# Adaptive layer norm with attention and a mixture of experts: gates floored on GpSimd, two attention transfers, new orders

## The edit

- The first modulation transfer takes three columns of wmod (shift, scale and gate of the attention part), the second the other three. The attention gate has a product of its own (`gate_a_column`), its bank is copied out by ScalarE.
- Both gates are floored on POOL, each by four operations on one column; before, VectorE did it for both at once.
- The attention weights come in two transfers: k and o from the SP queue, q, v and beta from the ACT queue.
- The rows of the norm's gain and shift are made and copied apart from the row of the expert gate.
- The router's three sums over the channels are one product of `mean_w` with 17 columns; the beta column is multiplied on VectorE beforehand.
- The biases of key, value and query are one step; all bias columns lie in one bank.
- The orders of all five engines' lists and the numbers of warm-up products change. The numbers of `keep_warm` add up to 87 before and 78 after.

The diff, cut to its core (declarations, renamed columns and semaphores left out):

```diff
-            attention_part = slice(0, GA * P)
-            rest = slice(GA * P, 6 * P)
+            attention_part = slice(0, (GA + 1) * P)
+            rest = slice((GA + 1) * P, 6 * P)
             sp.dma_start(x_tm[:, A.tok], x[:, A.tok]).then_inc(x_loaded[A.k], 16)
             sp.dma_start(wmod_sb[:, attention_part], wmod[:, attention_part]).then_inc(wmod_a_loaded, 16)
-            sp.dma_start(attn_in[:], attn).then_inc(attn_loaded, 16)
+            sp.dma_start(attn_in[:, 0:2 * P], attn[:, 0:2 * P]).then_inc(ko_loaded, 16)
             sp.dma_start(x_tm[:, B.tok], x[:, B.tok]).then_inc(x_loaded[B.k], 16)
...
+            def floor_gate(n):
+                at = slice(n, n + 1)
+                pool.wait_ge(raw_gate_done["ab"[n]], 1)
+                nc.gpsimd.tensor_scalar(half_sign[:, at], raw_gates[:, at], 0.0, -0.5, ALU.is_ge, ALU.add)\
+                    .then_inc(half_sign_done, 1)
+                pool.wait_ge(half_sign_done, n + 1)
+                nc.gpsimd.tensor_tensor(half_size[:, at], raw_gates[:, at], half_sign[:, at], ALU.mult)\
+                    .then_inc(half_size_done, 1)
+                pool.wait_ge(half_size_done, n + 1)
+                nc.gpsimd.tensor_scalar(twice_floor[:, at], half_size[:, at], GATE_FLOOR / 2, 4.0, ALU.max, ALU.mult)\
+                    .then_inc(twice_floor_done, 1)
+                pool.wait_ge(twice_floor_done, n + 1)
+                nc.gpsimd.tensor_tensor(gates[:, at], twice_floor[:, at], half_sign[:, at], ALU.mult)\
+                    .then_inc(gates_done, 1)
+
+            def gated_norm():
+                pool.wait_ge(gates_done, 1)
+                pool.wait_ge(small_loaded, 16)
+                nc.gpsimd.tensor_tensor(row_cols[:], small_sb[:, SMALL["ln_g"]:SMALL["ln_b"] + 1],
+                                        gates[:, 0:1].broadcast_to([P, 2]), ALU.mult).then_inc(row_cols_done, 1)
...
@@ -449,42 +490,48 @@
                                         ALU.add).then_inc(xb_done, 1)
 
 
+            negate_b_beta()
+            half_beta_bias()
             rstd("1", A)
+            floor_gate(0)
+            gated_norm()
             rstd("1", B)
+            floor_gate(1)
             add_shift(A)
             rstd("z", A)
             rstd("1", C)
             rstd("2", A)
+            split_w1(4)
+            split_w1(5)
+            split_w1(6)
+            split_w1(7)
+            add_shift(B)
+            rstd("z", B)
...
             act.dma_start(small_sb[:], small).then_inc(small_loaded, 16)
+            act.dma_start(attn_in[:, 2 * P:], attn[:, 2 * P:]).then_inc(attn_loaded, 16)
 
...
+            def keep_gate_a():
+                act.wait_ge(gate_a_ps_done, 1)
+                nc.scalar.activation(raw_gates[:, 0:1], ps1[:, 0:1], ACT.Copy).then_inc(raw_gate_done["a"], 1)
+
+            def keep_rows_a():
+                act.wait_ge(rows_a_ps_done, 1)
+                nc.scalar.activation(rows[:, 0:2].rearrange("p w c -> p (w c)"), ps1[:, P:3 * P], ACT.Copy)\
+                    .then_inc(rows_a_done, 1)
+
+            def keep_row_b():
+                act.wait_ge(row_b_ps_done, 1)
+                nc.scalar.activation(rows[:, GATE_B], up_ps[:, 2, 0:P], ACT.Copy).then_inc(row_b_done, 1)
...
 
 
+            keep_gate_a()
             repeat_beta()
             modulate_h(A)
             beta_root(A)
             vsum(A)
             beta(A)
             normalize("1", B)
-            copy_rows()
+            keep_rows_a()
+            keep_row_b()
             modulate_h(B)
+            round_w1(0)
             beta_root(B)
-            round_w1(0)
             vsum(B)
+            round_w1(1)
             beta(B)
+            round_w1(2)
             modulate_h2(A)
+            center_h2(A)
             round_h2(A)
+            gelu(A, 0, 0)
+            gelu(A, 0, 1)
             normalize("1", C)
-            gelu(A, 0, 0)
-            center_h2(A)
-            gelu(A, 0, 1)
             gelu(A, 1, 0)
-            round_w1(1)
-            round_w1(2)
             gelu(A, 1, 1)
             modulate_h(C)
             gelu(A, 2, 0)
             gelu(A, 2, 1)
+            gelu(A, 3, 0)
+            gelu(A, 3, 1)
+            narrow_vq()
...
             def modulation_b():
                 dve.wait_ge(mods_ps_done, 2)
-                nc.vector.tensor_scalar(scales[:, 1:2], ps2[:, CB:CB + 1], 1.0, None, ALU.add)
-                nc.vector.tensor_copy(mods[:, GA:], ps2[:, GA:GB + 1]).then_inc(mods_done, 1)
-
-
-            def sign_gates():
-                dve.wait_ge(mods_done, 2)
-                g = mods[:, GA:GB + 1:GB - GA]
-                nc.vector.tensor_scalar(sign[:], g, 0.0, 2.0, ALU.is_ge, ALU.mult).then_inc(sign_step, 1)
-                nc.vector.scalar_tensor_tensor(out=size[:], in0=g, scalar=-1.0, in1=g, op0=ALU.mult, op1=ALU.max)\
-                    .then_inc(size_done, 1)
-                dve.wait_ge(sign_step, 1)
-                nc.vector.tensor_scalar(sign[:], sign[:], -1.0, None, ALU.add).then_inc(sign_step, 1)
-
-            def floor_gates():
-                dve.wait_ge(sign_step, 2)
-                dve.wait_ge(size_done, 1)
-                nc.vector.scalar_tensor_tensor(out=gates[:], in0=size[:], scalar=GATE_FLOOR, in1=sign[:],
-                                               op0=ALU.max, op1=ALU.mult).then_inc(gates_done, 1)
-
-            def gated_gain():
-                dve.wait_ge(gates_done, 1)
-                nc.vector.tensor_scalar(row_cols[:], small_sb[:, SMALL["ln_g"]:SMALL["ln_b"] + 1], gates[:, 0:1], None,
-                                        ALU.mult).then_inc(row_cols_done, 1)
-
+                nc.vector.tensor_copy(raw_gates[:, 1:2], ps2[:, COLUMN[GB]:COLUMN[GB] + 1])\
+                    .then_inc(raw_gate_done["b"], 1)
...
                 dve.wait_ge(small_loaded, 16)
-                nc.vector.tensor_scalar(gate_gamma[:], small_sb[:, SMALL["gate"]:], col("gamma"), None, ALU.mult)\
+                nc.vector.tensor_scalar(gate_sums[:, E:2 * E], small_sb[:, SMALL["gate"]:], col("beta"), float(P),
+                                        ALU.mult, ALU.mult)
+                nc.vector.tensor_scalar(gate_gamma, small_sb[:, SMALL["gate"]:], col("gamma"), None, ALU.mult)\
                     .then_inc(gate_gamma_done, 1)
...
                 nc.vector.tensor_copy(gate_bias[:], ps2[:, 2 * E:3 * E])
-                nc.vector.tensor_tensor(shift_mid[:], mods[:, SB:SB + 1], ps2[:, 3 * E:3 * E + 1], ALU.subtract)\
+                nc.vector.tensor_tensor(shift_mid[:], shift_b, ps2[:, 3 * E:3 * E + 1], ALU.subtract)\
                     .then_inc(gate_done, 1)
 
 
             set_warm()
             stats("1", A)
-            negate_b_beta()
+            moments("1", A)
+            fold_gamma()
             silu_gate()
-            moments("1", A)
             silu()
             normalize("1", A)
             modulation_a()
+            sum_heads(0)
+            sum_heads(1)
+            repeat_heads(0)
+            repeat_heads(1)
+            shift_beta()
             narrow_beta_w()
-            sum_heads(0)
-            repeat_heads(0)
-            half_beta_bias()
-            shift_beta()
-            sum_heads(1)
-            repeat_heads(1)
-            shift_key_value()
+            shift_key_value_query()
             stats("1", B)
             moments("1", B)
             key_value(A)
+            modulation_b()
+            mean_part("1", B)
             scan(A)
-            modulation_b()
-            shift_query()
-            sign_gates()
-            mean_part("1", B)
-            floor_gates()
-            gated_gain()
+            shift_narrow()
             read_state(A)
             stats("1", C)
-            fold_gamma()
-            shift_narrow()
-            moments("1", C)
             stats("z", A)
             moments("z", A)
+            moments("1", C)
             center_z(A)
             residual_a(A)
             stats("2", A)
+            mean_part("1", C)
             moments("2", A)
             center_gate()
-            mean_part("1", C)
             normalize("2", A)
             key_value(B)
             scan(B)
             read_state(B)
+            low_h2(A)
             stats("z", B)
             moments("z", B)
+            read_routes(A)
             center_z(B)
+            router_mean_square(A)
             residual_a(B)
             stats("2", B)
-            read_routes(A)
             moments("2", B)
-            router_mean_square(A)
-            low_h2(A)
             router_variance(A)
             mean_part("2", B)
             scale_logits(A)
             shift_logits(A)
             sort_logits(A)
-            key_value(C)
             below_top(A)
             index_top(A)
-            scan(C)
-            read_state(C)
-            low_h2(B)
+            key_value(C)
             exp_denominator(A)
             exp_reciprocal(A)
-            read_routes(B)
-            stats("z", C)
             mark_top(A)
             exp_base(A)
```

(252 more changed lines are left out.)

124 lines of the change are left out of this document (52 added, 72 removed).

## The computation

```python
mod = (silu(c) @ wmod).reshape(8, 6, 1, -1)            # 8 entries, six columns of 128
sa, ca, ga, sb, cb, gb = (mod[:, n] for n in range(6))
ga = (2 * (ga >= 0) - 1) * maximum(abs(ga), 0.25)      # the gates, floored
gb = (2 * (gb >= 0) - 1) * maximum(abs(gb), 0.25)
h = layernorm(x) * (1 + ca) + sa
# attention: 16 heads of 8; q, k, v, beta from h; state = state * beta_t + k_t * sum(v_t),
# o_t = q_t * state summed; y = h + o @ Wo + b_o; then layernorm(y) * ln_g + ln_b
x = x + ga * attention(h)
h = layernorm(x) * (1 + cb) + sb
# router: rn = layernorm(h) * gamma + beta, softmax of rn @ gate_w.T, the two best of 8 experts
# expert e: gelu(h @ w1[e].T) @ w2[e].T, 128 -> 256 -> 128, all 8 computed, weighted and summed
x = x + gb * experts(h)
```

## The kernel as it stood

| what | value |
|---|---|
| median of 3 runs | 84.71 us (84.7 to 85.04) |
| the profiled execution's own time | 84.82 us |
| its span on the slowest core | 83.0 us (cores 80.7 to 83.0) |
| granted TensorE clock | 1.0 on every core |
| busy: PE, DVE, ACT, POOL | 77.1, 54.5, 41.3, 26.6 us |
| expert down products on PE | 29.5 us in 248 instructions |
| chain that ended last | PE 60%, DMA 7%, DVE 3%, ACT 2% of the span |
| second modulation transfer | 256 KB, issued at 2.58 us, landing 7.6 us later |
| attention weights | 264 KB, issued at 1.63 us, landing 4.2 us later |
| w1 | 1024 KB, issued at 3.53 us, landing 11.5 us later |

### One profiled run, no edit

How to read it: one execution, slowest core, us unless ns; L and a number is a source line. 1 busy time by engine, 2 the same in 40 slices (tenths; PEclk the granted TensorE clock), 3 DMA queues, 4 the chain that set the end, 5 groups by cost and what they waited for, 6 DMA issues and landing times.

```text
span 83.0 us, 1853 instructions; the slowest of 8 cores (80.7 to 83.0 us)
## 1 busy us (share of the span) xinstructions
PE 77.1 (93%) x591; PEld 72.3 (87%) x591; DVE 54.5 (66%) x267; ACT 41.3 (50%) x93; POOL 26.6 (32%) x50
## 2 busy tenths in 40 slices
PE   4999998999999979959999999999999999999950
PEld 4999987657995869949999999999999999999950
DVE  0243799879499444599999159799644566657580
ACT  4312527576995989907999397992420220000000
POOL 6030121838997997422848000500000000000000
PEclk9999999999999999999999999999999999999999
DMA  0948998100000086500000000001000000200003
GB/s 17 192 94 224 366 363 296 47 0 0 0 0 0 4 116 115 65 0 0 0 0 4 8 0 0 0 0 63 0 8 0 0 0 0 95 4 8 0 2 93
DMA packets 2458, 4.53 MB, mean 55 GB/s; under 512 B 400, under 2 KB 1936, under 8 KB 2192
## 3 DMA queue, kind: packets, MB, share of 16 engines
q1 hardware_dynamic: 2304, 4.40, 20.6%
q10 hardware_dynamic: 144, 0.01, 0.1%
HBM read 3.29 MB, written 0.52 MB: 46 GB/s over the span
## 4 chain that ended last, share of the span: by engine, by line
PE 60%; DMA 7%; DVE 3%; ACT 2%; issue 1%; SPq 1%; DVEq 0%
PE down_ps L1366 30%; DMA q_cm<-narrow_cm 7%; PE up_ps L1350 7%; PE up_ps L1353 7%; PE up_ps L1351 7%; PE up_ps L1346 3%; PE ps L1313 2%; DVE x_tm L906 2%; PE ps L1333 1%; PE ps L1179 1%; DVE o_cm L744 1%; PE ps L1267 1%; ACT hidden_cm L592 1%; ACT narrow_cm L558 1%; SPq L361 1%
## 5 line engine op out<-in xcount | busy, mean ns | idle before, releaser
L1366 PE MATMUL down_ps<-w_gated,hidden_cm 128*128 128x128 f32 x248 | 29.5, 275 | 0.0
L1366 PEld LDWEIGHTS down_ps<-w_gated,hidden_cm 128*128 128x128 f32 x248 | 29.0, 192 | 0.2 <-issue 0.2
L592 ACT ACTIVATE hidden_cm<-up_ps 128x384 f32<-128x384 f32 (+1 forms) x48 | 21.3, 456 | 12.3 <-PE up_ps L1353 11.3
L906 DVE SCALAR_TENSOR_TENSOR x_tm<-down_ps,comb_tm,x_tm 128x128 f32<-128x128 f32 x62 | 18.2, 345 | 8.8 <-PE down_ps L1366 8.5
L1350 PE MATMUL up_ps<-h_hi,w_hi 128*128 128x384 f32 (+1 forms) x40 | 14.5, 361 | 0.0
L1353 PE MATMUL up_ps<-h_lo,w_hi 128*128 128x384 f32 (+1 forms) x40 | 13.0, 325 | 0.0
L1351 PE MATMUL up_ps<-h_hi,w_lo 128*128 128x384 f32 (+1 forms) x40 | 13.0, 325 | 0.0
L1189 PE MATMUL down_ps<-warm 128*128 128x128 bf16 x87 | 8.4, 267 | 1.0 <-DVE warm L1008 1.0
L1189 PEld LDWEIGHTS down_ps<-warm 128*128 128x128 bf16 x87 | 7.6, 126 | 1.8 <-DVE warm L1008 1.0
L417 POOL TENSOR_TENSOR r<-mv,minus_half 128x3 f32<-128x3 f32 (+1 forms) x6 | 5.0, 830 | 9.4 <-DVE mv L696 9.4
L1351 PEld LDWEIGHTS up_ps<-h_hi,w_lo 128*128 128x128 f32 x40 | 7.6, 189 | 0.2
(11 more groups left out here) (155 smaller groups left out, 102.4 us busy)
## 6 DMA issues: line engine op xcount, KB each, us to landing
w<-in_w1T SPq DMA_DIRECT2D x1, 1024.0 KB, 11.5
w<-in_w2T SPq DMA_DIRECT2D x1, 1024.0 KB, 13.3
x_tm<-in_x SPq DMA_DIRECT2D x2, 192.0 KB, 6.9
attn_in<-in_attn SPq DMA_DIRECT2D x1, 264.0 KB, 4.2
wmod_sb<-in_wmod SPq DMA_DIRECT2D x1, 256.0 KB, 7.6
vsum_cm<-narrow_cm SPq DMA_DIRECT2D x1, 192.0 KB, 4.4
beta_cm<-narrow_cm SPq DMA_DIRECT2D x1, 192.0 KB, 4.2
q_cm<-narrow_cm SPq DMA_DIRECT2D x1, 192.0 KB, 5.7
```

Of the source, the lines that this page charges most:

```text
L592: nc.scalar.activation(hidden_of(g, e)[:, f], src, ACT.Gelu).then_inc(gelu_done, 1)
L906: ins = nc.vector.scalar_tensor_tensor(out=x2_tm[:, at], in0=down_bank(g, e, t), scalar=comb_tm[:, g.first_tile + t, e:e + 1], in1=x2_tm[: ...
L1366: ins = nc.tensor.matmul(down_bank(g, e, t), hidden_of(g, e)[:, f, tile(t)], w2_gated[:, e, f, :], start=f == 0, stop=f == 1)
```

## Expected

Up to about 20 us a chain over all engines was taken to bound the kernel, from then on TensorE. Front 0.5 plus middle 0.9 minus back 0.1 made 1.3 us, so 83.4 us; range 82.5 to 84.6.

## Timing with the edit

Slower: a run takes 5.6% more time than it did.

| | before | after |
|---|---|---|
| median time | 84.7 us (84.62 to 85.04, 4 runs) | 90.0 us (89.34 to 96.36, 4 runs) |
| ratio after / before | | 1.0558, 95% interval 1.0502 to 1.0613 |
| profiled execution, its own time and its span | 84.82 and 83.0 us | 89.34 and 87.6 us |
| spans of the cores in that execution | 80.7 to 83.0 us | 80.2 to 87.6 us |
| the four projection instructions of A (beta, v) | 1.11 us on all cores | 1.11 us on core 0, 1.65 to 2.06 us on the other seven |

What follows compares the result with a forecast made beforehand.

Steps and rivals of the forecast that it cites:

- Fewer warm-up products and earlier norms help before that: Front, before the scan: fewer warm-up products and earlier norms help, capped by the second transfer; no size of its own.
- The cap by the second transfer: Front: VectorE's second modulation copy stands before the scan; its weights land only near 10.2, so the scan can start later.
- The front: Up to about 20 us: earlier norm rows and fewer VectorE operations between scan and state read, against a later scan; net 0.5 us.
- The floored gate: Front: the gate on POOL, four short operations of about 1 us, should end just in time.
- The middle: From 20.1 to 37.0 us: of some 2.4 us TensorE idle time, 0.9 saved by earlier weight rounding, eviction and transfer.
- the 1.0 us wait for group C's attention output: Middle: 1.0 of the 2.4 us idle, behind a 5.74 us transfer; eviction, and with it the transfer, up to 1 us earlier.
- The back: PE solid from 37 to 79: nothing to gain; C's second-norm transposes have 6.7 us of products ahead, need about 7; 0.1 charged.
- The named way to the other side: VectorE's heavier queue ahead of C's scan and second norm makes PE wait over 2 us, ending at 85.3; slower 0.10.
- The sum: Whole kernel: front 0.5 + middle 0.9 - back 0.1 = 1.3 us gained, so 83.4 us.
- the strongest counter-case: PE waiting over 2 us behind VectorE's heavier queue ahead of C's scan and second norm; 85.3 us, slower 0.10.

## Looking back

### Why the prediction was wrong

The main cause of the outcome is TensorE's clock. The change left too little work on TensorE in the first 9 us: 34 warm-up products for 44 at the start and 14 for 24 behind the first modulation, with a wait of up to 1.7 us between them, as the modulation weights land later. On seven of eight cores the products ran at the 1.2 GHz level until 17 to 21 us, on some because the clock had not risen, on others because it rose and fell again: four projection instructions took up to 2.05 us instead of 1.11. With only the start filled up (64 products for 34) the changed kernel took 84.35 us instead of 90.0; on the slowest core the first modulation began at the same moment in both (6.45 and 6.46 us), and the span was 81.6 instead of 87.6 us.

- "Fewer warm-up products and earlier norms help before that." This is the step that failed. The forecast treated the warm-up products as delay ahead of useful work and gave their removal a small gain. They raise and hold the clock: the start as thin as the change made it cost 6.0 us on the slowest core, by the run with 64 products. The trace of before could have warned: 87 products that nobody reads, most of them placed where TensorE would wait for others, and on its core 6 warm-up products that take 0.11 us each in the first group of 44 and 0.07 in the eleven behind the first modulation.
- The cap by the second transfer: the forecast looked at the landing of the second modulation transfer (10.2 us) only. The first one, half as large again and beside a third transfer, lands later too. With the new transfers alone the kernel before took 0.7% longer (85.42 us, ratio 1.0068, 1.0018 to 1.0117): the first modulation starts 0.3 us later on average and the projections of A 0.6 us, part of it by slow products on one core. This term was missing from the sum. With the attention weights again in one transfer the wait for the modulation weights was 0.7 us at most, so most of the 1.7 us comes from the third transfer beside them.
- The front, 0.5 us gained: right where the clock holds, in size and by its mechanism. From the start of group A's projections to the start of the first expert up products the kernel before takes 11.47 us on every core (within 0.01); the one core of the changed kernel that kept its clock takes 10.85, and with 64 products at the start it is 10.86 on core 7: 0.6 us gained. On core 0, counted from the start of the projections, the scan starts 0.4 us later than before, as the forecast said it could, and the attention output is still ready 0.2 us earlier; its product follows after 0.25 us where it followed after 0.50. The floored gate took 1.3 us on GpSimd instead of about 1 and ended 0.15 us ahead of the attention output, just in time.
- The middle, 0.9 us gained: near in size, but not by the path that was named, and that part is luck. The forecast counted 2.4 us of idle time on TensorE; the windows of the core that it read show 1.6. It took the 1.0 us wait for group C's attention output as the kernel's own and expected the transfer ahead of it to start up to 1 us earlier. The copy out of PSUM does come 0.95 us earlier, but the transfer of `q_cm` is issued 9.36 us after the first up product, and 9.29 before, as it stands behind another in its queue's list that comes no earlier. What made the wait was one slow transfer: 5.7 us on the core of the page, 4.0 to 4.7 on the other seven, of which five show no wait at all and two 0.25 us. In the changed kernel it takes 4.4 to 4.8 us and no core waits. What the change itself removed on every core is the wait of 0.45 us ahead of the transposes of group B's second norm.
- The back, 0.1 us charged: right. Ahead of the transposes of C's second norm TensorE idles for 0.12 to 0.14 us on every core. From the first up product to the end of the span, middle and back together, the kernel before takes 61.6 to 62.9 us, mean 62.2, and longest on the core of the page; the changed kernel takes 61.7 or 61.8 on all eight cores. That is 1.2 us less on the slowest core of before, 0.5 on average, nothing on its fastest, where 0.8 was forecast. The named way to the other side, a heavier VectorE queue ahead of that norm, does not happen.
- The sum, 1.3 us: on the core that kept its clock the span is 80.2 us against 81.8 on the same core before, 1.6 us less. With the start filled by 64 products all eight cores show 1.1 us of gain behind the start of the projections (72.6 us from there to the end against 73.7, means of eight cores), but they reach that start at 9.3 us instead of 8.25, so the program is hardly faster than before: ratio 0.9975 (0.9940 to 1.0011). Gain and later start cancel. Part of the later start is the filler itself: the first modulation begins at 6.2 to 7.2 us there, and at 4.8 to 6.5 in the changed kernel.
- So the size of the sum was near, though the larger of its two gains rested in part on one slow transfer of one execution; what was missing is that every duration in it was taken at a clock that the change itself took away. The range ended 5.4 us below the result, and the strongest counter-case was sought in the wrong place.

How much each place of warm-up matters, by runs: the kernel before with 34 instead of 44 at the start loses nothing in its four shortest executions of eleven (ratio 1.0019, 0.9970 to 1.0068) and 0.7 us by the median of all, and there 24 products follow. The changed kernel with 44 at the start and 14 behind took 88.11 us, and with 34 and 24 it took 89.98 us, in spite of six cores in eight at the usual durations: two cores had waited 1.8 us for the weights, and the slowest core sets the time.

### What to carry to other kernels

Before taking out products that only keep TensorE busy, ask which durations behind them were measured at the high clock, and price the removal as those durations doubled: here that made 6.0 us. A wait that one core of one execution shows is to be looked up on the other cores before its removal is counted as a gain. Look at every core's own durations of known products, not at the slowest core's total: here 1.11 against 2.05 us for the projections sorted most cores at once, and the warm-up products ahead of them (0.11 us each at the low level) the rest. Filler ahead of a transfer has to be counted against the latest landing over the cores, not the usual one, since one uncovered core sets the time; filler that lasts longer than the landing delays the chain in its turn.

### What the runs showed of the hardware that was not expected

- The clock can fall with no gap on TensorE. With the attention weights in one transfer, core 0 issued without a wait from 4.85 to 7.74 us, with short groups of single-column products, two transposes and two groups of seven 128-column products, and the four projections at 7.74 us took 1.97 instead of 1.11 us; the granted clock reads 0.96 for 6 to 8 us and 0.50 for 8 to 10. The busy time of TensorE was 2.00 of 2.00 us in both stretches.
- Once low it stayed low for long: from about 7 until past 16 us on core 4 of the changed kernel, at a TensorE busy time of 3.00 of 3.00 us.
- A granted clock of 1.00 in the profile does not prove the high level. On core 7 of the changed kernel it prints 1.00 from start to end while products up to 20 us take twice their time, the first 34 included (0.11 us each); on cores where the clock was first high and then fell, 0.50 is printed. Durations of a known product are the safer witness.
- The clock is settled core by core in one execution: in the changed kernel with 24 products behind the modulation, six cores took 1.11 us and two 2.05 us for the same instructions. A wait of 1.8 us came ahead of both slow ones; in another run, with 44 products at the start and 14 behind, three cores took 2.05 us without any wait and one took 1.11 us after a wait of 1.14 us, so the wait alone does not sort them.
